# Where the third query tile of the second layer's attention is finished: ahead of the graph tiles, or among the first of them

## The chip, the cores and the metric

The kernel runs on one core of one Trainium2 chip. The time is the device time of one execution in microseconds (us); of several executions the median is given. A core has engines that each work through a queue of their own in order: TensorE (PE in the profile; its weight loads are PEld), VectorE (DVE), ScalarE (ACT), GpSimd (POOL) and SyncE (SP, which issues most of the transfers). They meet only at semaphores: an instruction can wait until a counter has reached a value.

## What is computed

Two layers over 1250 nodes with 768 features. In each layer a graph convolution and a mixer are added to the node features, and then an expert network. The change lies in the second layer, where the graph convolution is a graph attention with four heads and the mixer a linear attention:

```
# graph attention, first convolution (4 heads of 64)
e = leaky_relu(alpha_s[src] + alpha_d[dst], 0.2)
e = exp(e - segment_max(e, dst)[dst])
alpha = e / (segment_sum(e, dst)[dst] + 1e-16)
out = segment_sum(h[src] * alpha[:, :, None], dst) + bias
...
# mixer
phi_q, phi_k = l2norm(q), l2norm(k)
kv = sum(phi_k * v, axis=1)
out = (layernorm(phi_q * kv) * gamma + beta) @ w_proj
```

The graph is dense in the kernel: a table of edge counts (CT, one row for each source, one column for each target) takes the place of the edge list, so that a head is a sum of ten products, one for each tile of 125 source nodes, over all 1250 targets.

## The kernel before

The function `attention` (L2155) holds one block in which each engine has its own program, written out by hand. Two kinds of work are interleaved in it.

**Graph tiles.** There are 4 heads and 10 tiles of source nodes, 40 units u = 10 h + t. For each unit ScalarE computes two exponentials over 1250 targets (`exps`, L2139 and L2142), VectorE takes the greater one and multiplies it by the edge counts (`weigh`, L2149 and L2151), and TensorE multiplies the result into the head's sum (`unit`, L2260). The exponentials read the head's two rows of arms, spread over 125 partitions by a transfer (`load_arms`, issued at L105), one pair of buffers for even heads and one for odd. P1, which holds a unit's weights, has three buffers; `exps` of unit u waits until TensorE has summed unit u - 3.

**Query tiles.** There are 10 tiles q of 125 nodes. TensorE multiplies the tile by the query weights in two halves (`query`, L2237). ScalarE sums the squares (`square`, L2376), VectorE multiplies the tile by kv and takes mean and variance (`bare_rows`, L2456 to L2462), ScalarE takes the root (`root`, L2381), VectorE normalises (`normalise`, L2466 and L2469), TensorE transposes (`turn`, L2249) and ScalarE copies the transposed tile out with gamma and beta (`store`, L2386). There is one place for a tile's product (`pair`: `query` of the next tile waits for `square` and `bare_rows` of this one), one for its transpose (`turn` waits for the `store` before it), and two for its rows (`A[:, q % 2]`: `square` of tile q waits for `turn` of tile q - 2).

Exponential and root need different tables on ScalarE, so each `root` among the units has an ACT_TABLE_LOAD ahead of it and one behind it.

Tiles 0 to 2 are finished up to their normalised rows before the first unit, and the others run among the units, one in every five: `query` behind units 2 and 4, `square` and `bare_rows` behind the exponentials and weights of unit 6, `root` and `normalise` at unit 7, `turn` behind unit 8, `store` behind the exponentials of unit 10, and so on in steps of five. When all units are done, TensorE projects the tiles (`project`, L2273) and the second graph attention follows.

Of the kernel before, what the change touches and what calls it, by code (L numbers as in the profile page):

```python
# [215 lines left out]
def halves(ap):  # L216
    return ap.rearrange("p (a n) -> p a n", a=2)
# [1937 lines left out]
def attention(nc, k, a, hx, AS8, RUN, W, kvS, W2, GT):  # L2155
# [23 lines left out]
    with ExitStack() as ctx:  # L2179
# [16 lines left out]
        with nc.Block() as block:  # L2196
# [30 lines left out]
            def _(pe):  # L2227
                def query(q, h):

                    if h == 0:  # L2230
                        if q == 0:
                            pe.wait_ge(k.query_weights, 16)
                        else:
                            pe.wait_ge(squared, q)
                            pe.wait_ge(bare, q)
                    for c in range(KD):
                        mm = pe.matmul(k.PS[0:PT, PAIR + h, 0:HALF], k.FT[:, c, q * PT:(q + 1) * PT],  # L2237
                                       W[:, c, h * HALF:(h + 1) * HALF], start=(c == 0), stop=(c == KD - 1))
                    if h:
                        mm.then_inc(queries, 1)  # L2240

                def turn(q):
                    pe.wait_ge(normal, q + 1)
                    if q == 0:
                        pe.wait_ge(kv_kept, 1)
                    else:
                        pe.wait_ge(stored, q)
                    for c in range(KD):
                        mm = pe.transpose(k.PS[:, TURN + c // 3, (c % 3) * PT:(c % 3 + 1) * PT],  # L2249
                                          A[:, q % 2, c * 128:(c + 1) * 128], k.ident[0:PT, 0:PT])  # L2250
                    mm.then_inc(turned, 1)
# [37 lines left out]
                g1.turn_rows(pe)  # L2289
                query(1, 0)  # L2290
                query(1, 1)
                query(2, 0)
                query(2, 1)
                turn(0)
                pe.wait_ge(g1.row, 3)
                for h in range(heads):
                    for t in range(NT):
                        u = h * NT + t
                        unit(h, t)
                        if u in (0, 1):  # L2300
                            turn(1 + u)
                        if u % 5 == 2 and u < 35:
                            query(3 + u // 5, 0)
                        if u % 5 == 4 and u < 35:
                            query(3 + u // 5, 1)
                        if u % 5 == 3 and u >= 8:
                            turn(3 + (u - 8) // 5)
# [62 lines left out]
            @block.scalar  # L2370
            def _(act):
                def square(q):
                    act.wait_ge(queries, q + 1)
                    if q >= 2:
                        act.wait_ge(turned, q - 1)
                    act.activation(halves(A[:, q % 2, :]), pair, ACT.Square, accum_out=ss[:, q:q + 1]).then_inc(squared, 1)  # L2376

                def root(q):
                    act.wait_ge(aggregated, q + 1)
                    act.wait_ge(small, 2 * q + 1)  # L2380
                    act.activation(std[:, q:q + 1], mv[:, q, 1:2], ACT.Sqrt, bias=ss[:, q:q + 1]).then_inc(rooted, 1)  # L2381

                def store(q):
                    act.wait_ge(turned, q + 1)
                    for c in range(KD):
                        ins = act.activation(k.FT[:, c, q * PT:(q + 1) * PT],  # L2386
                                             k.PS[:, TURN + c // 3, (c % 3) * PT:(c % 3 + 1) * PT],
                                             ACT.Identity, bias=gc[:, 1, c:c + 1], scale=gc[:, 0, c:c + 1])
                    ins.then_inc(stored, 1)

                def take(h):

                    act.wait_ge(g1.summed, NT * (h + 1))
                    if h:
                        act.wait_ge(normed, h)
                    for b, (lo, n) in enumerate(CHUNKS):
                        ins = act.activation(sums[:, lo:lo + n], ACC[:, b, 0:n], ACT.Copy)
                    ins.then_inc(taken, 1)

                def finish(h):  # L2400
                    act.wait_ge(normed, h + 1)
                    at = width * (h % 2)
                    act.activation(GT[at:at + width, h // 2, :], tmp, ACT.Relu, bias=bc[:, h:h + 1]).then_inc(related, 1)

                square(0)
                root(0)
                square(1)
                root(1)
                square(2)
                root(2)  # L2410
                act.wait_ge(affine, 32)
                act.wait_ge(biases, 16)
                store(0)
                for h in range(heads):
                    for t in range(NT):
                        u = h * NT + t
                        g1.exps(act, u, h, t, 0, N)
                        if t == 1 and h:
                            take(h - 1)
                            if h >= 2:  # L2420
                                finish(h - 2)
                        if u in (2, 3):
                            store(u - 1)
                        if u % 5 == 1 and u >= 6:
                            square(3 + (u - 6) // 5)
                        if u % 5 == 2 and u >= 7:
                            root(3 + (u - 7) // 5)
                        if u % 5 == 0 and u >= 10:
                            store(3 + (u - 10) // 5)
                take(heads - 1)  # L2430
                store(NT - 1)
                finish(heads - 2)
                finish(heads - 1)
                for t in range(NT):
                    if t == 0:
                        act.wait_ge(far_made, 1)
                    if t >= 2:
                        act.wait_ge(run2, t - 1)
                    act.activation(absent[:, t % 2, :], k.CT[:, t, :], ACT.Relu, scale=NEG, bias=far[:]).then_inc(absents2, 1)
                    act.wait_ge(made2, t + 1)  # L2440
                    hidden = k.PS[0:PT, FEATURES + t % 2, 0:HID + 2]
                    act.activation(AS2[:, t, :], hidden[:, HID:HID + 2], ACT.Copy)
                    act.activation(hx2[:, t, 0:HID], hidden[:, 0:HID], ACT.Copy).then_inc(kept2, 1)
                for v in range(parts * NT):
                    g2.exps(act, v, 0, v % NT, v // NT * span, span)
                for t in range(NT):
                    act.wait_ge(row_turned, t + 1)
                    act.activation(GT[:, :, t * PT:(t + 1) * PT],
                                   k.PS[:, 6 + t % 2, 0:2 * PT].rearrange("p (c n) -> p c n", c=2), ACT.Copy).then_inc(row_kept, 1)

            @block.vector
            def _(dve):
                def bare_rows(q):

                    dve.wait_ge(squared, q + 1)
                    dve.tensor_tensor(halves(A[:, q % 2, :]), pair, halves(kvB[:]), ALU.mult).then_inc(bare, 1)  # L2456
                    dve.tensor_scalar(ss[:, q:q + 1], ss[:, q:q + 1], 1e-24, LN_EPS, ALU.max, ALU.mult).then_inc(small, 1)
                    dve.wait_ge(bare, q + 1)
                    for h in range(2):
                        dve.bn_stats(k.ST[:, q, h, :], A[:, q % 2, h * HALF:(h + 1) * HALF]).then_inc(stats, 1)  # L2460
                    dve.wait_ge(stats, 2 * q + 2)
                    dve.bn_aggr(mv[:, q, :], k.ST[:, q, :, :]).then_inc(aggregated, 1)  # L2462
# [60 lines left out]
                bare_rows(1)  # L2523
                normalise(1)
                dve.wait_ge(turned, 1)
                bare_rows(2)
                normalise(2)
                for h in range(heads):
                    for t in range(NT):
                        u = h * NT + t  # L2530
                        g1.weigh(dve, u, t, 0, N)
                        if t == 4 and h:
                            invert(h - 1)
                        if t == 8 and h:
                            share(h - 1)
                        if u % 5 == 1 and u >= 6:
                            bare_rows(3 + (u - 6) // 5)
                        if u % 5 == 2 and u >= 7:
                            normalise(3 + (u - 7) // 5)
# [147 lines left out]
```

## Time and profile before

| | us |
|---|---|
| median of 3 runs | 1840.38 (1838.41 to 1842.47) |
| the profiled execution | 1841.84 |
| its span, first to last instruction | 1839.9 |

The profiled execution has 1.94 us outside its span. TensorE is busy for 1598.2 us of the span, VectorE for 945.8, ScalarE for 661.4.
### The profile page before, as it was taken

The numbers are of one execution on the slowest core, as the hardware profiler recorded it, in microseconds if no ns is written. First come the engines' busy times: TensorE is split into PE (matmuls) and PEld (weight loads), VectorE is DVE, ScalarE is ACT, GpSimd is POOL, SyncE is SP. The second block draws the span as 40 slices with busy tenths as digits, with TensorE's granted clock in tenths as the row PEclk, the third lists the DMA queues.
The fourth block names the chain that finished last, engine by engine and source line by source line (L and its number), as shares of the span: only waits on it lengthen the run. The fifth ranks groups of instructions, "written<-read, shape, count | busy, mean of one in ns | idle before, by whom it ended". The sixth has DMA issues, their size and how long they took to land. (4 is left out here: it accounts for less than half of the span.)

```text
span 1839.9 us, 18864 instructions
## 1 busy us (share of the span) xinstructions
PE 1598.2 (87%) x6298; PEld 973.3 (53%) x6299; DVE 945.8 (51%) x1871; ACT 661.4 (36%) x1247; POOL 360.8 (20%) x308
## 2 busy tenths in 40 slices
PE   3989999599899999399999599996888899876798
PEld 2655555366565555266665356663444366644464
DVE  6745555799994222311111377654777554546122
ACT  2445554564331111011111234324888534322111
POOL 0577876000000000143443000000000000000453
PEclk9988999899999999599999799998999899988899
DMA  6210001200302332834442921012110100065564
GB/s 160 52 35 2 2 2 3 70 1 1 85 1 81 113 101 65 254 111 132 124 124 81 251 73 34 17 55 56 28 35 8 66 1 28 1 197 175 145 172 127
DMA packets 91316, 140.98 MB, mean 77 GB/s; under 512 B 49480, under 2 KB 61756, under 8 KB 90988
## 3 DMA queue, kind: packets, MB, share of 16 engines
q1 hardware_dynamic: 54758, 92.32, 17.4%
q0 software_dynamic: 34912, 47.66, 10.2%
q8 instruction: 44, 0.72, 0.2%
q10 hardware_dynamic: 1568, 0.01, 0.1%
q14 instruction: 34, 0.28, 0.0%
HBM read 109.35 MB, written 34.10 MB: 78 GB/s over the span
## 5 line engine op out<-in xcount | busy, mean ns | idle before, releaser
L1562 POOL DMA_INDIRECT moe_ring<-normal_rows,LT x40 | 48.5, 1212 | 1153.4 <-DVE LT L1505 1105.2
L272 POOL DMA_INDIRECT edge_list<-KEY,EPOS x160 | 195.1, 1219 | 116.1 <-DVE EPOS L1415 56.0
L1624 PE MATMUL PS<-moe_W,moe_ring 128*125 x480 | 166.6, 498 | 3.0 <-ACT moe_ring L1686 3.0
L1646 PE MATMUL PS<-moe_W,moe_ring 128*125 x480 | 161.6, 486 | 2.1 <-ACT moe_ring L1696 2.1
L341 PE MATMUL PS<-dst_hot,src_hot 125*125 125x500 bf16 (+1 forms) x630 | 124.1, 355 | 21.0 <-DVE dst_hot L469 21.0
L806 PE MATMUL PS<-XN_layer,gcn_block 125*125 125x384 f32 x400 | 135.1, 495 | 0.0
L2260 PE MATMUL PS<-attention_P,hx 125*65 125x500 f32 (+1 forms) x240 | 98.7, 556 | 34.7 <-DVE attention_P L2151 34.6
L1624 PEld LDWEIGHTS PS<-moe_W,moe_ring 128*125 128x125 f32 x480 | 89.0, 192 | 60.8 <-issue 8.8
L1744 DVE TENSOR_TENSOR moe_ring<-PS,moe_ring 125x768 f32<-125x768 f32 x40 | 38.3, 958 | 161.2 <-PE PS L1646 161.2
L1646 PEld LDWEIGHTS PS<-moe_W,moe_ring 128*125 128x125 f32 x480 | 87.0, 188 | 57.1 <-issue 2.6
L341 PEld LDWEIGHTS PS<-dst_hot,src_hot 125*125 125x125 bf16 x630 | 84.0, 143 | 61.8 <-DVE dst_hot L469 24.5
L469 DVE TENSOR_SCALAR dst_hot<-iota_nodes,edge_ends 125x1250 bf16<-125x1250 f16 x210 | 114.4, 545 | 0.0
L2149 DVE TENSOR_TENSOR attention_P<-attention_P,RUN 125x1250 f32<-125x1250 f32 (+1 forms) x60 | 74.1, 1235 | 65.6 <-ACT attention_P L2142 65.6
L1686 ACT ACTIVATE moe_ring<-PS 128x750 f32<-128x750 f32 x40 | 31.9, 797 | 198.9 <-PE PS L1613 198.9
L806 PEld LDWEIGHTS PS<-XN_layer,gcn_block 125*125 125x125 f32 x400 | 74.7, 190 | 52.0 <-issue 2.0
L1736 DVE COPY moe_ring<-PS 125x384 f32<-125x384 f32 x40 | 22.3, 558 | 145.0 <-PE PS L1624 145.0
L406 ACT ACTIVATE count_part<-PS 125x500 uint16<-125x500 f32 (+1 forms) x126 | 62.1, 524 | 73.0 <-PE PS L341 73.0
L2273 PE MATMUL PS<-mixer_W,FT_layer 128*125 128x384 f32 x240 | 82.8, 500 | 5.8 <-ACT FT_layer L2386 3.6
L2237 PE MATMUL PS<-mixer_W,FT_layer 128*125 128x384 f32 x240 | 84.0, 503 | 3.1 <-DVE attention_rows L2456 3.1
L1838 PE MATMUL PS<-mixer_W,FT_layer 128*125 128x384 f32 x240 | 81.7, 498 | 3.0 <-ACT FT_layer L1894 3.0
L1696 ACT ACTIVATE moe_ring<-PS,moe_bs 128x125 f32<-128x125 f32 x120 | 35.2, 364 | 136.7 <-PE PS L1634 136.7
L2260 PEld LDWEIGHTS PS<-attention_P,hx 125*65 125x65 f32 x240 | 33.5, 145 | 95.9 <-issue 66.7
(350 smaller groups left out, 2790.9 us busy)
## 6 DMA issues: line engine op xcount, KB each, us to landing
moe_W<-in_L_ffn_w_fc SPq DMA_DIRECT2D x8, 1152.0 KB, 7.6
moe_W<-in_L_ffn_w_proj SPq DMA_DIRECT2D x8, 1152.0 KB, 14.0
moe_W<-in_L_ffn_W SPq DMA_DIRECT2D x8, 1152.0 KB, 11.3
normal_rows<-moe_rt_Z SPq DMA_DIRECT2D x20, 336.0 KB
front_YG<-y_rows SPq DMA_DIRECT2D x10, 672.0 KB
attention_arms<-arms_rows SPq DMA_DIRECT2D x10, 546.9 KB
mixer_W<-in_L_mix_w_qkv SPq DMA_DIRECT2D x2, 2304.0 KB, 9.0
X<-in_x SPq DMA_DIRECT2D x5, 672.0 KB
```

Of the source, the lines that this page charges most:

```text
L272: pool.indirect_dma_start(out=k.edge_list, out_offset=bass.IndirectOffsetOnAxis(ap=k.EPOS[:, c:c + 1], axis=0), in_=k.KEY[:, c:c + 1], in_ ...
L341: mm = pe.matmul(bank(p, n), hs[:, s, :], hd[:, s, lo:lo + n], start=(c == 0), stop=(c == EPER - 1))
L406: act.activation(part[:, g % 2, lo:lo + n], bank(p, n), ACT.Copy).then_inc(kept, 1)
L469: dve.tensor_scalar(hd[:, s, :], iota[:], ends[:, 1, e:e + 1], None, ALU.is_equal).then_inc(hot, 1)
L806: mm = pe.matmul(k.PS[0:PT, 2 * (d % 2) + h, 0:HALF], block_of[:, d % 2, s, :], HS[:, s, h * HALF:(h + 1) * HALF], start=(s == 0), stop=(s ...
L1624: mm = pe.matmul(k.PS[0:PT, 2 + j % 2, 0:F0], XT[:, c, :], W1[:, bass.ds(e, 1), c, :].rearrange("p o n -> p (o n)"), start=(c == 0), stop= ...
L1646: mm = pe.matmul(k.PS[0:PT, 5 + h, 0:HALF], GT[:, c, :], W2[:, bass.ds(e, 1), c, h * HALF:(h + 1) * HALF].rearrange("p o n -> p (o n)"), s ...
L1838: mm = pe.matmul(k.PS[0:PT, bank + h, 0:HALF], k.FT[:, c, t * PT:(t + 1) * PT], weights[:, c, h * HALF:(h + 1) * HALF], start=(c == 0), st ...
L2149: dve.tensor_tensor(p, p, self.P2[:, u % 2, 0:n], ALU.max).then_inc(self.larger, 1)
L2237: mm = pe.matmul(k.PS[0:PT, PAIR + h, 0:HALF], k.FT[:, c, q * PT:(q + 1) * PT], W[:, c, h * HALF:(h + 1) * HALF], start=(c == 0), stop=(c ...
L2260: mm = pe.matmul(ACC[:, b, 0:n], hx[:, t, h, :], P1[:, u % 3, lo:lo + n], start=(t == 0), stop=(t == NT - 1))
L2273: mm = pe.matmul(k.PS[0:PT, 6 + h, 0:HALF], k.FT[:, c, t * PT:(t + 1) * PT], W[:, c, h * HALF:(h + 1) * HALF], start=(c == 0), stop=(c == ...
```

## The change

Only the order of instructions changes. TensorE transposes tile 0 ahead of the query product of tile 2, and tile 2 behind unit 5 instead of unit 1. On ScalarE the squares of tile 2 move behind the exponentials of unit 1, its root behind those of unit 3 and its copy-out behind those of unit 6. On VectorE the rows of tile 2 move behind the weights of unit 1 and their normalisation behind those of unit 3. No instruction is added but the two table loads that the moved root brings, and no transfer is moved.

```diff
@@ TensorE
                 query(1, 0)
                 query(1, 1)
+                turn(0)
                 query(2, 0)
                 query(2, 1)
-                turn(0)
                 pe.wait_ge(g1.row, 3)
                 for h in range(heads):
                     for t in range(NT):
                         u = h * NT + t
                         unit(h, t)
-                        if u in (0, 1):
-                            turn(1 + u)
+                        if u in (0, 5):
+                            turn(1 + u // 5)
@@ ScalarE
                 square(1)
                 root(1)
-                square(2)
-                root(2)
                 act.wait_ge(affine, 32)
                 act.wait_ge(biases, 16)
                 store(0)
...
-                        if u in (2, 3):
-                            store(u - 1)
+                        if u == 1:
+                            square(2)
+                        if u == 2:
+                            store(1)
+                        if u == 3:
+                            root(2)
+                        if u == 6:
+                            store(2)
                         if u % 5 == 1 and u >= 6:
                             square(3 + (u - 6) // 5)
@@ VectorE
                 dve.wait_ge(turned, 1)
-                bare_rows(2)
-                normalise(2)
...
+                        if u == 1:
+                            bare_rows(2)
+                        if u == 3:
+                            normalise(2)
```

On TensorE, ahead of unit 0 (L2112 is the transpose of the arms' rows, L2237 a query product, L2249 a turn, L2260 a unit), the difference reads:

```order
 L2112 MATMUL PS<-ident,arms_BB 8x125 x10
-L2237 MATMUL PS<-mixer_W,FT_layer 125x384 x24
+L2237 MATMUL PS<-mixer_W,FT_layer 125x384 x12
 L2249 MATMUL PS<-ident,attention_rows 128x125 x6
+L2237 MATMUL PS<-mixer_W,FT_layer 125x384 x12
 L2260 MATMUL PS<-attention_P,hx 65x500 x2
 L2260 MATMUL PS<-attention_P,hx 65x250
```

The turn of tile 0 now stands between the products of tiles 1 and 2 instead of behind both.

On ScalarE, from the root of tile 0 to the first exponential, there stood before (L2376 is the squares, L2381 the root, L2386 the copy-out):

```order
L2381 ACTIVATE attention_std<-attention_mv,attention_ss 125x1
L2376 ACTIVATE attention_rows,attention_ss<-PS 125x768
L2381 ACTIVATE attention_std<-attention_mv,attention_ss 125x1
L2376 ACTIVATE attention_rows,attention_ss<-PS 125x768
L2381 ACTIVATE attention_std<-attention_mv,attention_ss 125x1
L2386 ACTIVATE FT_layer<-PS,attention_gc 128x125 x6
L2139 ACT_TABLE_LOAD
L2139 ACTIVATE RUN<-attention_arms,arms_AS 125x1250
```

In the changed kernel the same place, from the root of tile 0 on, reads:

```order
L2381 ACTIVATE attention_std<-attention_mv,attention_ss 125x1
L2376 ACTIVATE attention_rows,attention_ss<-PS 125x768
L2381 ACTIVATE attention_std<-attention_mv,attention_ss 125x1
L2386 ACTIVATE FT_layer<-PS,attention_gc 128x125 x6
L2139 ACT_TABLE_LOAD
L2139 ACTIVATE RUN<-attention_arms,arms_AS 125x1250
```

The squares and the root of tile 2 are gone from it, and the copy-out of tile 0 follows the root of tile 1.

On ScalarE, from the exponentials of unit 6 to those of unit 7, the changed kernel has the following rows, of which the L2386 was not there before:

```order
L2139 ACTIVATE RUN<-attention_arms,arms_AS 125x1250
L2142 ACTIVATE attention_P<-attention_arms,AS 125x1250
L2386 ACTIVATE FT_layer<-PS,attention_gc 128x125 x6
L2376 ACTIVATE attention_rows,attention_ss<-PS 125x768
L2139 ACTIVATE RUN<-attention_arms,arms_AS 125x1250
L2142 ACTIVATE attention_P<-attention_arms,AS 125x1250
```

The copy-out of tile 2 (L2386) now stands ahead of the squares of tile 3 (L2376).

## Rows read from the trace of the kernel before

**Rows 1.** Waits from 1272 to 1560 us: waiter, releaser, total us, times, longest.
```profile
PE PS L2260 <- DVE attention_P L2151: 34.6, 12, 12.8
ACT FT_layer L2386 <- PE PS L2249: 20.6, 7, 3.6
```

**Rows 2.** Timeline ahead of the units: start, length, engine, line, [idle before <- releaser].
```profile
1248.04 0.68 DVE L2469 TENSOR_SCALAR attention_rows<-attention_rows,attention_mv,attention_std 125x768 f32<-125x768 f32 x1
...
1255.39 9.67 PE L2237 MATMUL PS<-mixer_W,FT_layer 128*125 128x384 f32 x24 [2.07 <-DVE attention_rows L2456]
...
1256.58 0.30 ACT L2381 ACTIVATE attention_std<-attention_mv,attention_ss 125x1 f32<-125x1 f32 x1 [2.32 <-DVE attention_mv L2462]
...
1264.90 0.81 PE L2249 MATMUL PS<-ident,attention_rows 125*128 125x125 f32 x6
...
1265.80 0.81 ACT L2376 ACTIVATE attention_rows<-PS 125x768 f32<-125x768 f32 x1 [8.93 <-PE PS L2249]
...
1269.30 2.17 ACT L2386 ACTIVATE FT_layer<-PS,attention_gc 128x125 f32<-128x125 f32 x6
...
1272.78 1.34 ACT L2139 ACTIVATE RUN<-attention_arms,arms_AS 125x1250 f32<-125x1250 f32 x1
```

**Rows 3.** Windows: length, busy PE PEld DVE ACT POOL, PEclk, DMA share, GB/s.
```profile
1261.00:1262.00 1.00, 1.00 (x5) 0.57 (x4) 0.00 (x0) 0.00 (x0) 0.00 (x0) 1.00 0.05 20
...
1280.00:1282.00 2.00, 2.00 (x4) 0.61 (x3) 2.00 (x2) 0.26 (x1) 0.00 (x0) 0.50 0.00 0
```

**Rows 4.** Timeline of units 0 to 6.
```profile
1278.48 4.40 PE L2260 MATMUL PS<-attention_P,hx 125*65 125x500 f32 x6 [12.78 <-DVE attention_P L2151]
...
1281.11 1.46 DVE L2149 TENSOR_TENSOR attention_P<-attention_P,RUN 125x1250 f32<-125x1250 f32 x1
...
1283.75 2.19 ACT L2386 ACTIVATE FT_layer<-PS,attention_gc 128x125 f32<-128x125 f32 x6 [3.49 <-PE PS L2249]
1285.80 1.36 ACT L2139 ACTIVATE RUN<-attention_arms,arms_AS 125x1250 f32<-125x1250 f32 x1
...
1298.12 4.04 PE L2237 MATMUL PS<-mixer_W,FT_layer 128*125 128x384 f32 x12
...
1301.99 4.36 PE L2260 MATMUL PS<-attention_P,hx 125*65 125x500 f32 x12
1302.19 0.81 ACT L2376 ACTIVATE attention_rows<-PS 125x768 f32<-125x768 f32 x1 [4.37 <-PE PS L2237]
```

**Rows 5.** VectorE on tile 2: first and last instruction of its bare rows.
```profile
1266.80 0.96 DVE L2456 TENSOR_TENSOR attention_rows<-PS,attention_kvB 125x768 f32<-125x768 f32 x1 [9.02 <-ACT attention_rows L2376]
...
1268.85 0.21 DVE L2462 BATCH_NORM_AGGREGATE attention_mv<-ST 125x2 f32<-125x12 f32 x1
```

**Rows 6.** ScalarE around the root of tile 3.
```profile
1302.99 1.33 ACT L2139 ACTIVATE RUN<-attention_arms,arms_AS 125x1250 f32<-125x1250 f32 x1
1304.21 1.32 ACT L2142 ACTIVATE attention_P<-attention_arms,AS 125x1250 f32<-125x1250 f32 x1
1305.56 1.28 ACT L2381 ACT_TABLE_LOAD   x1
...
1308.46 1.34 ACT L2139 ACTIVATE RUN<-attention_arms,arms_AS 125x1250 f32<-125x1250 f32 x1
```

**Rows 7.** TensorE at units 7, 12 and 37.
```profile
1308.58 2.32 PE L2260 MATMUL PS<-attention_P,hx 125*65 125x500 f32 x6 [2.23 <-DVE attention_P L2151]
...
1330.22 3.78 PE L2260 MATMUL PS<-attention_P,hx 125*65 125x500 f32 x6 [2.30 <-DVE attention_P L2151]
...
1446.57 4.01 PE L2260 MATMUL PS<-attention_P,hx 125*65 125x500 f32 x6 [2.53 <-DVE attention_P L2151]
```

**Rows 8.** Timeline behind the units.
```profile
1458.34 1.32 ACT L2397 ACTIVATE RUN<-PS 65x500 f32<-65x500 f32 x3 [7.17 <-PE PS L2260]
...
1613.11 0.46 SPq L1139 DMA_DIRECT2D gmlp_b<-in_L_gnn_bm  x1
...
1622.11 11.70 PE L1154 MATMUL PS<-GT,gmlp_w 128*128 128x500 f32 x24 [11.27 <-DMA gmlp_b<-in_L_gnn_bm]
```

## The prediction

> **What bounds the kernel now.** I read the page first. TensorE is the busiest engine, but the shares are means over stages with different limits, so they cannot price a change in one stage. I went on to the table of waits of the stretch that holds the change, 1272 to 1560 us [rows 1]. It shows two kinds of wait that matter: TensorE's units wait 34.6 us for VectorE's weights, 12.8 of them in a single wait, and ScalarE's copies wait 20.6 us for TensorE's turns, in seven waits. So no engine bounds the units alone. The three hand work to each other, and a delay on any of them that reaches a turn or a query product is passed on.
>
> Then the timeline ahead of the units [rows 2]. The reader is to see a straight line that ends in the first exponential. Root of tile 1 on ScalarE (1256.58 to 1256.88), then 8.93 us of idle while TensorE makes tile 2's product (1255.39, 9.67 long) and only after it the turn of tile 0 (1264.90), then squares (1265.80), rows and root of tile 2, the copy of tile 0 (1269.30), and the exponential at 1272.78. Unit 0 starts at 1278.48 after an idle of 12.78 [rows 4].
>
> **What carries to the end.** Behind the last unit everything waits in turn: ScalarE waited 7.17 us for it [rows 8]. The one long wait for a transfer later, 11.27 us at 1622.11, is for a load that is issued at 1613.11, when the attention is over [rows 8], so it moves along. I take a gain at the end of the units as a gain of the kernel. No transfer is moved by the change; SP only issues those that wait for the units, with the units.
>
> **The early start.** Turn 0 now stands between the products of tiles 1 and 2. There TensorE idles 2.07 us ahead of 1255.39, and the turn needs 0.81; its rows are normalised at 1248.04 + 0.68 = 1248.72 [rows 2]. It costs nothing there. So the copy of tile 0 follows the root of tile 1 at 1256.90 instead of 1269.30: 12.40 us earlier, and the first exponential comes at 1260.38. Are its arms there? The transfers of heads 0 and 1 have nearly ended at 1261: the DMA share is 0.05 in the microsecond from there [rows 3]. Bounds: no delay if head 0's half is there by 1260.4, 1.6 us if it needs the last byte at 1262. Its transfers are issued first, so I take no delay.
>
> **The first units, step by step.** Unit 0 starts at 1278.48 - 12.40 = 1266.08. Tile 2's product, begun at 1255.39, is done by then even at the old pace (1265.06).
> - TensorE at full clock: a unit takes 2.10 from start to start (two take 4.36 with the last one's tail [rows 4]). Turn 1 at 1268.18, ScalarE's copy of tile 1 at 1269.05, the next exponentials 2.05 later (1283.75 to 1285.80 before [rows 4]), at 1271.10.
> - VectorE gets bare rows of tile 2 behind the weights of unit 1, which end at 1268.8: 1266.80 to 1269.06 before, 2.2 us [rows 5]. Each half of a unit's weights takes 1.46 [rows 4], so unit 2's are ready at 1268.8 + 2.2 + 2.95 = 1273.9. TensorE idles from 1271.1 to 1274.0.
> - ScalarE gets the squares of tile 2 (0.9, behind unit 1) and the root with two table loads behind unit 3. The price of the root is in the rows of tile 3: from the second exponential at 1304.21 to the next first one at 1308.46 are 4.25 us, where two exponentials otherwise follow in 1.22 [rows 6]; 3.03 us for root and both loads. Unit 3's second exponential starts at 1272.33, so unit 4's first at 1276.58, its weights are ready 2.57 + 0.04 + 2.95 later, 1282.14, and unit 4 starts at 1282.27. TensorE, which did unit 2, a product (3.87 to the next unit, as from 1298.12 to 1301.99 [rows 4]) and unit 3, would be free at 1282.04: the two paths end together.
> - So the second half of tile 3's product starts at 1284.43 (it was 1298.12) and unit 5 at 1288.30.
>
> The table loads are where a rule speaks against the change. The trace shows a load of 1.28 us and 3.03 us for the whole detour [rows 6]. The Trainium skill, "ScalarE: Activation LUTs", section "What ACT_TABLE_LOAD costs", gives about 1.28 us for the load, which the trace agrees with, and as much again for a drain, 2.66 us for each switch; by it the detour would be an estimated 5.6 us. The sum goes by the 3.03.
>
> **The new wait.** ScalarE's copy of tile 2 stands ahead of the squares of tile 3, and waits for turn 2, which TensorE reaches only behind unit 5: 1288.30 + 2.10 + 0.81 = 1291.21. With the copy's 2.05, squares of tile 3 start at 1293.29. Before, they started at 1302.19, directly behind the product [rows 4]. ScalarE idles some 7 us there (unit 6's exponentials end near 1284), and with it VectorE, whose next instructions are the rows of tile 3 and the weights of unit 7. The lead over the old kernel is 1302.19 - 1293.29 = **8.90 us**; without this wait it would have been 13.9.
>
> **The clock.** From here on the order is the old one, but TensorE now idles from 1293.5 to unit 7 at 1308.58 - 8.90 = 1299.68: 6.2 us instead of 2.23 [rows 7]. Behind its idle of 12.78, unit 0 took 4.40 instead of 2.32 us [rows 4, 7]: the granted clock was 0.50 there [rows 3], 1.2 GHz. I take the same for unit 7: 2.1 us. It is passed on, since ScalarE waits for every one of the seven turns behind it [rows 1]. That leaves 6.8. The new idles ahead of units 0 and 2 are 2.6 and 2.9 us. Of seven idles of 2.2 to 3.0 us (at units 7, 12, ... 37) five were followed by the lower clock, at 1.46 to 1.69 us each (3.78 at the first and 4.01 at the last, against 2.32 at unit 7, which kept its clock [rows 7]), about 1.6; so the bounds here are 0 and 3.2. One of the two falls with a chance of 1 - (2/7)^2 = 0.92, and two hardly, since a late unit 0 fills the idle ahead of unit 2: 0.92 x 1.6 = 1.5. The five of the later cycles I leave as they are.
>
> Sum: 8.9 - 2.1 - 1.5 = **5.3 us**. On the profiled execution (1839.9 + 1.94 around the span = 1841.84) that gives 1836.5. That execution lies 1.46 above the median of the runs, well inside their spread of 4; the forecast for a median is 1840.38 - 5.3 = **1835.1**.
>
> **The rivals.**
> - *Half clock for longer* (0.17). Units 0 and 2 both fall (3.2) and unit 7 takes the product behind it along (2.1 + 1.6, as tile 2's product lost 1.6: 9.67 against 2 x 4.04 [rows 2, 4]). For it: five of seven such idles fell. Against it: a late unit 0 shortens the next idle. 8.9 - 3.2 - 3.7 = 2.0 gained: 1838.4.
> - *Unit 7 keeps its clock* (0.08) or its loss is hidden: 8.9 gained, 1831.5. Against it speaks unit 0 behind its long idle.
> - *The first arms come last* (0.03): the start loses 1.6, so 3.7 gained: 1836.7. The change then does less than it says, because transfers and not tile 2 hold the exponentials.
> - *Each switch of table costs its 1.28 us once more* (0.02): 2.6 later for unit 4, 2.7 gained, 1837.7. The seven roots of the old units speak against it [rows 6]. It is the rule of the ScalarE page of the Trainium skill cited above.
> - *TensorE stays at 1.2 GHz through the first units* (0.04), and the kernel gets slower. From unit 0 to the end of tile 3's product there are 19.6 us of work at full clock (five units, a turn, two halves of 4.04). At half clock throughout, the product ends at 1266.08 + 39.2 = 1305.3; unit 5 and turn 2 add 5.8 and the copy 2.05, so the squares start at 1313.2, 11 us later than before: 1851.4. It turns slower once 17.8 us of that stretch run at 1.2 GHz. Against it: behind the longest idle, the turn that followed unit 0 had ended by 1283.75, 0.87 us after the unit's 4.40 [rows 4], so the clock was back or nearly so within 5 us of work. The Trainium skill, "TensorE: Matmul & The Clock Gate", section "What's actually happening", says that the low clock is the default and that activity releases it; the rows agree, as the low stretches follow idles.
>
> **How the numbers follow.** My forecast, 4 to 7 us gained, has a chance of 0.66, and the rivals the rest. Two executions of this kernel can differ by as much as 0.2%, 3.7 us, so less than that counts as no change. Faster: forecast, unit 7's clock and half of the late arms, 0.76. Same: half clock for longer, the dearer switch and the other half, 0.20. Slower: 0.04. The range of 8 in 10 takes in the bounds 8.9 and 2.0: 1831.4 to 1838.4.
>
> **What would show it.** Right: copy of tile 0 near 1256.9, first exponential near 1260.4; an idle of about 2.9 us on TensorE ahead of unit 2; one of about 7 on ScalarE ahead of the copy of tile 2; 6 on TensorE ahead of unit 7, which takes 4 us or more; squares of tile 3 some 7 to 9 us earlier, and the last unit 5 earlier. Wrong: a first exponential that waits for its arms, a second long wait of the units, or a later stage that gives the lead back at a transfer.

## The result, and the profile after

The changed kernel takes 1833.51 us (median of 6, 1831.57 to 1836.10), the kernel before 1839.83 beside it (median of 6). The ratio is 0.9968 with a 95% interval of 0.9954 to 0.9982: 3.3 to 8.5 us less, by the medians 6.3. The forecast was 1835.1 in a range of 1831.4 to 1838.4, and 5.3 less.

The profiled execution after took 1832.81 us with a span of 1831.1. Its times can't be set beside those of before as they stand: the squares of tile 0, which lie ahead of every edit, already start 1.70 us earlier (1243.30 before). So places are counted from there. The table sets the kernel before, the forecast (its times less 1243.30, with the 1.5 us added that it took off for the clock at units 0 and 2) and the trace after beside each other.

| us behind the squares of tile 0 | before | forecast | after |
|---|---|---|---|
| first exponential | 29.48 | 17.08 | 16.95 |
| unit 4 | 52.66 | 40.5 | 40.51 |
| squares of tile 3 | 58.89 | 51.5 | 51.52 |
| unit 7 | 65.28 | 57.9 | 57.94 |
| copy of tile 3 | 74.25 | 69.0 | 69.70 |
| last unit | 212.69 | 207.4 | 208.30 |

ScalarE's timeline after (start, length, engine, line, [idle before <- releaser]) shows the first exponential, the squares of tile 3 (L2376 at 1293.13) and the copy of tile 3 (the last line), and among them the new wait; the same places before are in [rows 2, 4, 6]:

```profile
1241.61 0.81 ACT L2376 ACTIVATE attention_rows<-PS 125x768 f32<-125x768 f32 x1 [23.69 <-PE PS L2237]
...
1254.88 0.30 ACT L2381 ACTIVATE attention_std<-attention_mv,attention_ss 125x1 f32<-125x1 f32 x1 [2.32 <-DVE attention_mv L2466]
1255.08 2.17 ACT L2386 ACTIVATE FT_layer<-PS,attention_gc 128x125 f32<-128x125 f32 x6
1257.27 1.28 ACT L2139 ACT_TABLE_LOAD   x1
1258.56 1.34 ACT L2139 ACTIVATE RUN<-attention_arms,arms_AS 125x1250 f32<-125x1250 f32 x1
...
1268.95 2.19 ACT L2386 ACTIVATE FT_layer<-PS,attention_gc 128x125 f32<-128x125 f32 x6 [2.13 <-PE PS L2249]
...
1272.23 1.35 ACT L2142 ACTIVATE attention_P<-attention_arms,AS 125x1250 f32<-125x1250 f32 x1
1273.61 1.28 ACT L2381 ACT_TABLE_LOAD   x1
1274.90 0.29 ACT L2381 ACTIVATE attention_std<-attention_mv,attention_ss 125x1 f32<-125x1 f32 x1
1275.21 1.28 ACT L2139 ACT_TABLE_LOAD   x1
1276.51 1.34 ACT L2139 ACTIVATE RUN<-attention_arms,arms_AS 125x1250 f32<-125x1250 f32 x1
...
1291.08 2.19 ACT L2386 ACTIVATE FT_layer<-PS,attention_gc 128x125 f32<-128x125 f32 x6 [7.09 <-PE PS L2249]
1293.13 0.83 ACT L2376 ACTIVATE attention_rows<-PS 125x768 f32<-125x768 f32 x1
...
1311.31 2.19 ACT L2386 ACTIVATE FT_layer<-PS,attention_gc 128x125 f32<-128x125 f32 x6 [4.41 <-PE PS L2249]
```

The copy of tile 0 follows the root of tile 1 at once, and the first exponential has no wait in brackets: its arms were there. The copy of tile 2 then waits 7.09 us for its turn, and the squares of tile 3 stand behind it. The copy of tile 3 at 1311.31 waits 4.41, where it waited 1.61 before: TensorE has become late. Before:

```profile
1317.55 2.19 ACT L2386 ACTIVATE FT_layer<-PS,attention_gc 128x125 f32<-128x125 f32 x6 [1.61 <-PE PS L2249]
```

TensorE's timeline after shows why; the same places before are in [rows 2, 4, 7]:

```profile
1251.46 0.81 PE L2249 MATMUL PS<-ident,attention_rows 125*128 125x125 f32 x6
1253.69 7.98 PE L2237 MATMUL PS<-mixer_W,FT_layer 128*125 128x384 f32 x24 [1.43 <-DVE attention_rows L2460]
1264.33 3.94 PE L2260 MATMUL PS<-attention_P,hx 125*65 125x500 f32 x6 [2.66 <-DVE attention_P L2151]
...
1272.09 2.31 PE L2260 MATMUL PS<-attention_P,hx 125*65 125x500 f32 x6 [1.07 <-DVE attention_P L2151]
...
1282.11 2.32 PE L2260 MATMUL PS<-attention_P,hx 125*65 125x500 f32 x6 [1.74 <-DVE attention_P L2151]
...
1288.14 2.26 PE L2260 MATMUL PS<-attention_P,hx 125*65 125x500 f32 x6
1290.24 0.80 PE L2249 MATMUL PS<-ident,attention_rows 125*128 125x125 f32 x6
1290.88 2.26 PE L2260 MATMUL PS<-attention_P,hx 125*65 125x500 f32 x6
1299.55 4.43 PE L2260 MATMUL PS<-attention_P,hx 125*65 125x500 f32 x6 [6.41 <-DVE attention_P L2151]
1303.77 4.75 PE L2237 MATMUL PS<-mixer_W,FT_layer 128*125 128x384 f32 x12
```

Turn 0 (1251.46) lies in the old idle, and tile 2's product behind it takes 7.98 us instead of 9.67. Unit 0 behind its idle of 2.66 takes 3.94. Unit 4 (1282.11) waits 1.74. Turn 2 (1290.24) follows unit 5, and behind 6.41 us of idle unit 7 takes 4.43 and the product 4.75 instead of 2.32 and 4.03. Windows there (length, busy PE PEld DVE ACT POOL, PEclk, DMA share, GB/s) give the clock, as in [rows 3]:

```profile
1299.00:1301.00 2.00, 1.45 (x2) 0.52 (x3) 1.25 (x3) 1.99 (x3) 0.00 (x0) 0.50 0.00 0
1301.00:1304.00 3.00, 3.00 (x6) 1.25 (x5) 1.94 (x2) 3.00 (x3) 0.00 (x0) 0.50 0.00 0
```

It is 1.2 GHz in both. The waits from 1272 to 1560 us (waiter, releaser, total, times, longest) move as these rows say, against the 34.6 and 20.6 of [rows 1]: the units wait less for VectorE, and the copies more for turns. In the changed kernel two waits come ahead of 1272 and are to be added: 2.66 us at unit 0 and 2.13 at the copy of tile 1, which makes 30.0 and 29.3.

```profile
PE PS L2260 <- DVE attention_P L2151: 27.3, 10, 6.4
ACT FT_layer L2386 <- PE PS L2249: 27.2, 7, 7.1
```

Of the 8.8 us between the two spans, 4.4 are the units' (212.69 against 208.30). 1.70 lie ahead of them and 2.7 behind, where both kernels have the same instructions; behind the units the first wait is the old one, 7.17 us for the last unit, as in [rows 8]. Such differences come without any edit: in the twelve traces of this case the squares of tile 0 start between 1240.51 and 1246.08, and the span from the start of the last unit to the end is 379.77 to 383.91 us, the longest being that of the kernel before.

### The profile page after: what moved, and what is told of

It reads as the page before. It is cut to its first block and busy times, and to the rows that moved or that the text cites. A ratio compares the mean times of both kernels' runs of the same rounds, so it can differ in the third digit from the quotient of the medians.

```text
span 1831.1 us, 18866 instructions
## 1 busy us (share of the span) xinstructions
PE 1596.5 (87%) x6298; PEld 972.7 (53%) x6299; DVE 945.0 (52%) x1871; ACT 663.0 (36%) x1249; POOL 360.7 (20%) x308
## 5 line engine op out<-in xcount | busy, mean ns | idle before, releaser
L2260 PE MATMUL PS<-attention_P,hx 125*65 125x500 f32 (+1 forms) x240 | 102.1, 570 | 30.1 <-DVE attention_P L2151 30.0
L2237 PE MATMUL PS<-mixer_W,FT_layer 128*125 128x384 f32 x240 | 82.3, 495 | 2.4 <-DVE attention_rows L2460 2.4
L2260 PEld LDWEIGHTS PS<-attention_P,hx 125*65 125x65 f32 x240 | 34.1, 148 | 94.1 <-issue 59.5
```

The source lines that it names most:

```text
L2260: mm = pe.matmul(ACC[:, b, 0:n], hx[:, t, h, :], P1[:, u % 3, lo:lo + n], start=(t == 0), stop=(t == NT - 1))
```

## The experiments

Each was timed beside the kernel before on the same chip; the ratio is against that. Places are again counted from the squares of tile 0. "The change" is the changed kernel. The experiments ran in three groups, on two chips, and the kernel before took 1837.84 us (median) beside the first (turn 2 behind unit 3, the copy of tile 2 behind unit 7, extra products ahead of unit 7, turn 0 alone), 1837.85 beside the two with full clock on both sides and 1839.07 beside the others, against 1839.83 beside the change. So medians of different groups are compared by their ratios; the places carry the argument.

**Turn 2 behind unit 3.** Does the wait at the copy of tile 2 cost what it seems to?

```diff
-                        if u in (0, 5):
-                            turn(1 + u // 5)
+                        if u in (0, 3):
+                            turn(1 + u // 3)
...
-                        if u == 6:
+                        if u == 5:
                             store(2)
```

> The turn of tile 2 stands behind unit 3 instead of unit 5, and its copy on ScalarE behind the exponentials of unit 5 instead of unit 6. Theory (ScalarE's wait for this turn gives away about 5 us, and the idle that it makes on TensorE lowers the clock for unit 7): the squares of tile 3 start 46.5 to 48 us behind those of tile 0 (51.5 in the changed kernel, 58.9 before), ScalarE has no wait over 1 us ahead of the copy of tile 2, the idle ahead of unit 7 is 2 to 3 us instead of 6.4, and the time is 5 to 7 us below the changed kernel's: 1826.5 to 1828.5. Rival (TensorE's own work sets the first units, and the wait only shows it): the squares stay at 51 to 52 us and the time within 2 us of 1833.5.

1826.81 us, ratio 0.9943 (0.9929 to 0.9958). The squares of tile 3 start 45.43 behind those of tile 0. ScalarE's and TensorE's timelines:

```profile
1282.30 2.19 ACT L2386 ACTIVATE FT_layer<-PS,attention_gc 128x125 f32<-128x125 f32 x6 [1.18 <-PE PS L2249]
...
1288.27 0.81 ACT L2376 ACTIVATE attention_rows<-PS 125x768 f32<-125x768 f32 x1 [1.34 <-PE PS L2237]
```

```profile
1294.96 3.91 PE L2260 MATMUL PS<-attention_P,hx 125*65 125x500 f32 x6 [2.52 <-DVE attention_P L2151]
```

The copy waits 1.18 instead of 7.09 (under 1 was expected), and the squares wait for the product, as before the change. The theory holds. A bit more than the forecast 46.5 to 48 was won since unit 0 kept its clock here (2.28); unit 7 did not, behind 2.52 us of idle. By the ratios the gain over the change is some 4.6 us, though the two intervals just overlap.

**The copy of tile 2 behind unit 7.** Is it the turn's place on TensorE, or the order on ScalarE?

```diff
-                        if u == 6:
+                        if u == 7:
                             store(2)
```

> The changed kernel with the copy of tile 2 behind the exponentials of unit 7 instead of unit 6, so behind the squares of tile 3; the turn stays behind unit 5. Theory (what costs is that ScalarE, in order, holds the squares of tile 3 behind the copy): the squares of tile 3 start 46 to 47.5 us behind those of tile 0, directly behind the product, and the time is 4 to 7 us below the changed kernel's: 1826.5 to 1829.5. Rival (the place of the turn on TensorE costs, not the order on ScalarE): squares at 51 us or more, or the time within 2 us of 1833.5.

1827.37 us, ratio 0.9940 (0.9923 to 0.9957); the squares at 46.79, although unit 0 was late (3.98).

```profile
1287.35 0.81 ACT L2376 ACTIVATE attention_rows<-PS 125x768 f32<-125x768 f32 x1 [4.36 <-PE PS L2237]
...
1290.60 2.17 ACT L2386 ACTIVATE FT_layer<-PS,attention_gc 128x125 f32<-128x125 f32 x6
```

The turn is where the change has it, and the copy finds it done. It was the order on ScalarE: the waiting copy held the squares behind it.

**Turn 2 behind unit 6.** The same wait made longer.

```diff
-                        if u in (0, 5):
-                            turn(1 + u // 5)
+                        if u in (0, 6):
+                            turn(1 + u // 6)
```

> The changed kernel with the turn of tile 2 one unit later still, behind unit 6. Theory (the squares of tile 3 wait for the turn and the copy, one for one): the squares start 53 to 54 us behind those of tile 0 (51.5 less what a full clock at unit 0 gives, in the changed kernel; each unit is 2.1), TensorE's idle ahead of unit 7 stays near 6.3, and the time is 1 to 3 us above the changed kernel's 1833.5. Rival (the wait is covered, and something else holds the squares): squares and time unchanged within 0.5 and 1.

1834.68 us, ratio 0.9978 (0.9968 to 0.9989).

```profile
1295.00 2.19 ACT L2386 ACTIVATE FT_layer<-PS,attention_gc 128x125 f32<-128x125 f32 x6 [9.19 <-PE PS L2249]
```

The wait is 9.19 instead of 7.09, and the squares are at 53.66 instead of 51.52: 2.1 us, one unit, one for one. The idle ahead of unit 7 did not stay near 6.3; it grew to 8.51, since unit 6 now ends ahead of the turn. In the time, 1.2 us more than the change by the medians, the intervals of the ratios overlap, so only the places show it.

**Extra products ahead of unit 7.** Nine products into an unused bank, inside the idle, to see what the clock costs there.

```diff
                         if u % 5 == 4 and u < 35:
                             query(3 + u // 5, 1)
+                        if u == 6:
+                            for c in range(9):
+                                pe.matmul(k.PS[0:PT, 3, 0:HALF], k.FT[:, c % KD, 9 * PT:10 * PT],
+                                          W[:, c % KD, 0:HALF], start=True, stop=True)
```

> The changed kernel with nine extra products (6.0 us of TensorE's work into a bank that nobody reads) behind unit 6, where TensorE idles 6.4 us. Theory (the idle lowers the clock, and the lower clock costs 2.8 us at unit 7 and the product behind it): unit 7 takes 2.3 instead of 4.43 us, the product 4.04 instead of 4.75, the copy of tile 3 starts 67 us behind the squares of tile 0 instead of 69.7, and the time falls by 2 to 3 us to 1830.5 to 1831.5. Rival (the loss is hidden behind ScalarE and VectorE): the copy of tile 3 stays at 69.7 and the time at 1833.5 within 1.5.

1829.96 us, ratio 0.9957 (0.9941 to 0.9973).

```profile
1265.71 2.28 PE L2260 MATMUL PS<-attention_P,hx 125*65 125x500 f32 x6 [2.66 <-DVE attention_P L2151]
...
1279.49 4.66 PE L2260 MATMUL PS<-attention_P,hx 125*65 125x500 f32 x12
...
1292.70 5.97 PE L2308 MATMUL PS<-mixer_W,FT_layer 128*125 128x384 f32 x18
1299.28 2.32 PE L2260 MATMUL PS<-attention_P,hx 125*65 125x500 f32 x6 [0.60 <-DVE attention_P L2151]
1301.44 4.03 PE L2237 MATMUL PS<-mixer_W,FT_layer 128*125 128x384 f32 x12
```

From the squares to the copy of tile 3 are 15.38 us, against 18.17 in the change: 2.8 less, which is 4.43 + 4.75 against 2.32 + 4.03. The copy is at 65.26, earlier than expected, because unit 0 also kept its clock in this execution (2.28, the first line), which the edit can't have done. In the time the interval overlaps that of the change; the 2.8 us are shown by the places.

**Turn 0 alone.** The kernel before with one edit.

```diff
+                turn(0)
                 query(2, 0)
                 query(2, 1)
-                turn(0)
```

> The kernel before with one edit of the change alone: the turn of tile 0 ahead of tile 2's product; tile 2 is finished ahead of the units as before. Theory (the early start comes from tile 2's chain leaving the head; the turn alone only leaves the queue ahead of tile 2's squares and fills an idle): the first exponential starts 0.8 to 2.4 us earlier against the squares of tile 0 (29.5 us before, 16.95 in the changed kernel), and the time is 0.8 to 3 us below before's 1839.8. Rival (the late turn of tile 0 was what held the exponentials): the first exponential comes 8 us or more earlier.

1837.84 us, ratio 0.9999 (0.9984 to 1.0013). The start is as expected: the first exponential comes at 27.08, 2.40 us earlier, of which tile 2's product at full clock makes 1.7 (7.98 us instead of 9.67). So the rest of the change's 12.53 us comes from tile 2 leaving the head. The time is not as expected: no gain is seen.

```profile
1303.19 3.44 PE L2260 MATMUL PS<-attention_P,hx 125*65 125x500 f32 x6 [2.23 <-DVE attention_P L2151]
1306.42 4.65 PE L2237 MATMUL PS<-mixer_W,FT_layer 128*125 128x384 f32 x12
```

In this execution unit 7 lost its clock behind the same 2.23 us of idle behind which it kept it in [rows 7]. A lead of 3.17 at the squares of tile 3 was 1.5 at the copy, and 0.05 at the last unit, as unit 38 took 4.43 too. Whether other executions lose it there as well stays open; the interval reaches to 2.9 us faster.

**The same with full clock on both sides.** The kernel before with two extra products ahead of tile 2's, sixteen ahead of unit 0 and three ahead of units 7, 12, ... 37; and the change with three ahead of unit 0, nine ahead of unit 7 and three ahead of units 12 to 37, in the manner of

```diff
+                        if u % 5 == 1 and u >= 6:
+                            for c in range(3):
+                                pe.matmul(k.PS[0:PT, 3, 0:HALF], k.ones[0:PT, 0:PT], kvS[:, 0:HALF],
+                                          start=True, stop=True)
```

> The kernel before with extra products in TensorE's idles: two ahead of tile 2's product, sixteen ahead of unit 0, three ahead of each of units 7, 12, ... 37. Theory (the low clock costs the old kernel 1.5 us at tile 2, 2.1 at unit 0 and some 8 in the later units): all these units take 2.3 us, the squares of tile 3 start 55 us behind those of tile 0 instead of 58.9, and the time is 8 to 12 us below before's: 1827 to 1831. Rival (the clock matters only where the changed kernel idles long): less than 4 us below.

> The changed kernel with extra products in TensorE's idles: three ahead of unit 0, nine ahead of unit 7, three ahead of each of units 12 to 37. Theory (at full clock the change is worth 13.9 less the wait of 5 at tile 2's copy, less what the old kernel loses to the clock ahead of these squares: 5 us): the squares of tile 3 start 49.9 us behind those of tile 0, and the time is 4 to 6.5 us below that of the kernel before with extra products: 1821 to 1825. Rival (the change's gain is mostly a better clock): within 2 us of the kernel before with extra products.

Before with extra products: 1829.73 us, ratio 0.9951 (0.9938 to 0.9965), 8.1 below the kernel before. The change with them: 1824.23, ratio 0.9924 (0.9911 to 0.9938). The share of the clock from 1240 to 1460 us rises from 0.92 to 0.98, in the order before, before with extra products, change with extra products:

```profile
1240.00:1460.00 220.00, 180.27 (x537) 85.58 (x535) 153.13 (x171) 157.40 (x195) 0.00 (x0) 0.92 0.13 39
```

```profile
1240.00:1460.00 220.00, 203.21 (x631) 100.81 (x630) 152.57 (x172) 160.31 (x200) 0.00 (x0) 0.98 0.13 40
```

```profile
1240.00:1460.00 220.00, 201.34 (x630) 99.94 (x629) 153.04 (x166) 165.54 (x204) 0.00 (x0) 0.98 0.14 40
```

Units 7 to 37 take 2.3 us in both. One miss: sixteen products were too few, and unit 0 of the old order still lost its clock, so its squares of tile 3 are at 56.57 and not 55:

```profile
1275.82 3.98 PE L2260 MATMUL PS<-attention_P,hx 125*65 125x500 f32 x6 [2.46 <-DVE attention_P L2151]
```

The change's are at 49.88, as forecast for full clock (1293.29 - 1243.30 = 49.99). The last units are at 203.80 and 197.12, 6.68 apart; less the 1.66 of unit 0 that is an estimated 5.0 us for the change of order alone, and the medians are 5.5 apart.

**Towards a better kernel.** Two further edits, alone and together, on the kernel with turn 2 behind unit 3: the turns of tiles 3 to 9 directly behind units 7, 12, ..., and three extra products ahead of units 0, 7, 12, ... 37.

```diff
+                        if u % 5 == 2 and u >= 7:
+                            turn(3 + (u - 7) // 5)
                         if u % 5 == 2 and u < 35:
                             query(3 + u // 5, 0)
...
-                        if u % 5 == 3 and u >= 8:
-                            turn(3 + (u - 8) // 5)
```

> The kernel with the turn of tile 2 behind unit 3 and its copy behind the exponentials of unit 5, and also the turns of tiles 3 to 9 directly behind units 7, 12 and so on, ahead of the query product, instead of one unit and a half product later. Theory (what is left are ScalarE's waits for turns, 20.6 us in seven before, which also pass TensorE's low clock on): ScalarE's waits for turns nearly vanish, and the time is 2 to 4 us below the 1826.8 of the kernel with tile 2's turn alone: 1823 to 1825. Rival (the waits move to the next squares, which then wait longer for the product): the time stays within 1.5 us of 1826.8.

> The kernel with the turn of tile 2 behind unit 3, and three extra products of 2 us together ahead of unit 0 and ahead of units 7, 12, ... 37, into a bank that nobody reads. Theory (idles of 2.2 to 3 us lower TensorE's clock in about five of eight cases, at 1.5 us or more each, and ScalarE's waits pass it on): all units take 2.3 us, none of 0, 7, ... 37 over 2.6, and the time is 4 to 8 us below 1826.8: 1819 to 1823. Rival (the low clock is hidden in these cycles): the units are short and the time within 1.5 us of 1826.8, or above it by what the extra work costs.

> Both: the turns of all tiles early and the extra products in the idles. Theory (at full clock the early turns have little left to win, since the waits for turns mostly pass on a late TensorE): 0 to 1.5 us below the kernel with the extra products alone, 1818 to 1822. Rival (the early turns win the same 2 to 4 us whatever the clock): 2 to 4 us below it.

Early turns: 1823.67 us, ratio 0.9917 (0.9904 to 0.9931), as expected; ScalarE's waits for turns nearly vanish (they were 20.6 in [rows 1]):

```profile
ACT FT_layer L2386 <- PE PS L2249: 2.2, 1, 2.2
```

Extra products: 1816.84, ratio 0.9879 (0.9864 to 0.9895), 10.0 below the same kernel without them by the medians, some 11.8 by the ratios, and 2 below the expected range. Both: 1815.41, ratio 0.9873 (0.9855 to 0.9891), again below the expected 1818 to 1822 and the fastest of all, 1.3% below the kernel before. At full clock the early turns add 1.4 us by the medians, inside the intervals, and in the profiled executions the last unit comes 1.36 earlier (191.86 against 193.22). The extra products compute nothing that is used; they only keep TensorE from idling.

## Why the prediction was right, and where it missed

- **The early start** held to 0.13 us: 12.53 instead of 12.40 (29.48 less 16.95). Turn 0 cost nothing, and the arms were there.
- **The first units** held: unit 4 at 40.51 against 40.5. That VectorE's and ScalarE's new work and TensorE's end together at unit 4 is seen where unit 0 kept its clock: with the extra products ahead of unit 7, units 3 and 4 took 4.66 us together, where two otherwise take 4.36, so unit 4 waited 0.3 (forecast: free at 1282.04, started at 1282.27). In the change unit 0 made ScalarE late, and TensorE waited 1.74. The root with its two loads took 1276.51 - 1272.23 = 4.28 from one exponential to the next, so 3.06 above the usual 1.22, as forecast from [rows 6]. By the Trainium skill's 2.66 us for each switch ("ScalarE: Activation LUTs", section "What ACT_TABLE_LOAD costs") it would have been an estimated 5.6; the measurement differs and decides: each load starts at most 0.03 us behind the exponential or root ahead of it.
- **The new wait** held: 7.09 us on ScalarE, 6.41 on TensorE ahead of unit 7. Moving the turn earlier took it away but for 1.18 us, moving the copy later took it all, and moving the turn one unit later cost a unit. This is shown. Without the wait the prediction has a lead of 13.9 at full clock; its rows give 13.7 (the squares start 4.07 behind the product [rows 4], so 1284.43 + 4.07 = 1288.50), and with turn 2 behind unit 3 it was 13.46. The sum does not use it.
- **The clock at unit 7** held in kind, and its term was mis-sized: 2.1 us forecast, 2.78 measured (8.81 from unit 7 to unit 8, against 6.03 before), because the product behind it was slowed as well (4.75 against 4.03), which the sum left out. It is the reason why the lead at the copy of tile 3 was 4.55 and not 5.3. The trace before had shown such a product, behind unit 17:

```profile
1353.55 3.22 PE L2260 MATMUL PS<-attention_P,hx 125*65 125x500 f32 x6 [2.54 <-DVE attention_P L2151]
1356.57 4.86 PE L2237 MATMUL PS<-mixer_W,FT_layer 128*125 128x384 f32 x12
```

The prediction counts 1.46 to 1.69 us for each of five low stretches; for this one, and for unit 22 (3.33), that is right only with the product behind, as the unit alone lost 0.90 and 1.01.

- **The clock at units 0 and 2** came as worked out in this execution: unit 0 fell (3.94 instead of 2.32), and being late it shortened the idle ahead of unit 2 to 1.07. The chance of 0.92 that one falls looks too high. Six traces have this idle of 2.66 or 2.67 us ahead of unit 0 and no extra products there: the change and the runs with turn 2 behind unit 3 or unit 6, the copy of tile 2 behind unit 7, the extra products ahead of unit 7, and the early turns. Unit 0 took 3.59 to 3.98 in four of them and 2.28 in two, and in these two unit 2 kept its clock as well.
- **The later cycles**, left as they were, again had low stretches, but not the same ones: units 17, 22, 27, 32, 37 and 38 (3.23 to 3.98), where it had been 12, 17, 22, 32 and 37. The lead ends at 4.4.
- **What carries to the end.** The prediction takes the wait of 11.27 us as the one long wait for a transfer behind the units. There is a longer one, for the arms of the second graph attention, before and after:

```profile
ACT RUN L2139 <- DMA attention_arms<-arms_rows: 18.0, 1, 18.0
```

```profile
ACT RUN L2139 <- DMA attention_arms<-arms_rows: 18.3, 1, 18.3
```

It moved along with the units, so the conclusion stands.

- **The sum** of 5.3 compares with 4.4 in the pair of profiled executions, an estimated 5.0 at full clock, and 6.3 by the medians (3.3 to 8.5). The agreement of the total is in part luck: which idles lower the clock changes from one execution to the next, and the 4.4 us of that pair outside the units are no part of the change.
- **The rivals.** Of *half clock for longer* a part came: the product behind unit 7 was slowed, by 0.7 us and not 1.6, and units 0 and 2 did not both fall. Full clock at unit 7 and the lower clock in every first unit did not come. The rule of the table switch and late arms are refuted by the rows above.

## What to carry to other kernels

When a step is moved in among others, look at what it waits for and what stands behind it on its engine: the lead here was 12.2 us at the second half of tile 3's product (54.81 against 42.66 behind the squares of tile 0), and a waiting copy placed one slot ahead of the squares, whose product was done sooner than the copy's turn, gave 4.8 of it back. Price an idle on TensorE with the slower work behind it, all of it, not the first instruction alone. With leads of a few us, count places from a point ahead of the edits, because whole spans of two executions differ by as much.

## What the runs showed of the hardware

Products on TensorE that nobody uses made the kernel faster: three of them (2.1 us) in each idle of 2.2 to 3.0 us ahead of units 7, 12, ... 37, with two more ahead of tile 2's product and sixteen ahead of unit 0, took 8.1 us off the old order, as the granted clock over the units rose from 0.92 to 0.98. In the better order (turn 2 behind unit 3), three ahead of each of units 0, 7, 12, ... 37 took off 10.0 us by the medians, and the clock rose from 0.94 to 0.98. By the ratios of 0.9951 and 0.9968 the extra products did at least as much for the old order as the change under study.

Which idle is followed by 1.2 GHz is not settled by its length. Unit 7 kept 2.4 GHz behind 2.23 us in one execution (2.32) and lost it behind 2.23 us in another (3.44), and unit 0 behind 2.66 or 2.67 us lost it in four traces and kept it in two. What else decides it stays open.
